# One table of sums with matched neighbouring columns in a graph network kernel

### What does this kernel compute?

```python
def _L1_gnn_ref(x, edge_index, W1, b1, W2, b2, Wl, bl):
    row, col = (edge_index[0], edge_index[1])
    n, d = x.shape
    xc = x[row]
    xn = x[col]
    h = jax.nn.relu(xc @ W1[:d] + xn @ W1[d:] + b1)
    mask = jax.nn.sigmoid(h @ W2 + b2)[:, 0]
    seg_sum = jax.ops.segment_sum(mask, row, num_segments=n)
    w = mask / (seg_sum[row] + 1e-09)
    agg = jax.ops.segment_sum(w[:, None] * xn, row, num_segments=n)
    deg = jax.ops.segment_sum(jnp.ones_like(mask), row, num_segments=n)
    out_emb = jnp.where((deg > 0)[:, None], 0.5 * x + 0.5 * agg, x)
    return jax.nn.relu(out_emb @ Wl + bl)
...
h = jnp.maximum(_layernorm(x, axis=-1), 0.0)
x = x + _L1_gnn_ref(h, edge_index, L1_gnn_W1, L1_gnn_b1, L1_gnn_W2, L1_gnn_b2, L1_gnn_Wl, L1_gnn_bl)
```

### What was edited?

There is one table. Two neighbouring columns, even and odd, form a pair. VectorE also compares the odd column's keys with the even column's, and TensorE adds the odd column's matching messages to the even column's sums in a second product; an odd edge with a match in its own column or in the even one goes to a spare row. GpSimd issues the two adds of a pair one behind the other, and ahead of a pair it waits until all earlier adds have landed; two picks follow a pair in place of one after each add. The table has 128 more spare rows. `nodes_out` loads the one table, and `attention` zeroes one table.

```diff
-                for table in sums:
-                    sp.dma_start(table[bass.ds(c * (P * EC), P * EC), :].rearrange("(p j) f -> p (j f)", p=P),
-                                 zeros[:, :]).then_inc(zeroed, 16)
+                sp.dma_start(sums[bass.ds(c * (P * EC), P * EC), :].rearrange("(p j) f -> p (j f)", p=P),
+                             zeros[:, :]).then_inc(zeroed, 16)
...
+            sp.dma_start(sums[P * T:P * T + P, :], zeros[:, 0:AGG]).then_inc(zeroed, 16)
...
-            def add(c, b, j):
-
-                wait_apart(pool, k.pool_past, added[j % 2], 16 * (PER * c + j // 2))
-                pool.indirect_dma_start(sums[j % 2][:, :], bass.IndirectOffsetOnAxis(at_out[b][:, j:j + 1], 0),
-                                        out[b][:, j, :], None, compute_op=ALU.add).then_inc(added[j % 2], 16)
+            def add_two(c, b, j):
+
+                wait_apart(pool, k.pool_past, added, 16 * (EC * c + j))
+                for i in (j, j + 1):
+                    pool.indirect_dma_start(sums[:, :], bass.IndirectOffsetOnAxis(at_out[b][:, i:i + 1], 0),
+                                            out[b][:, i, :], None, compute_op=ALU.add).then_inc(added, 16)
 
             def chunk(c, b, ahead=True):
 
                 if ahead:
                     wait_apart(pool, k.pool_past, ready, c + 3)
                     pick(b, 0)
+                    pick(b, 1)
                 wait_apart(pool, k.pool_past, v_kept, NV * c + NV)
                 wait_apart(pool, k.pool_past, to_done, c + 1)
-                for j in range(EC):
-                    add(c, b, j)
-                    if ahead and j + 1 < EC:
-                        pick(b, j + 1)
+                for j in range(0, EC, 2):
+                    add_two(c, b, j)
+                    if ahead and j + 2 < EC:
+                        pick(b, j + 2)
+                        pick(b, j + 3)
...
-                        ins = v.scalar_tensor_tensor(out=same[b][:, j, :], in0=ps_r[:, i * P:(i + 1) * P],
-                                                     scalar=keys[b][:, j:j + 1], in1=k.upto[:, :],
-                                                     op0=ALU.is_equal, op1=ALU.mult, accum_out=cnt[b][:, j:j + 1])
+                        v.scalar_tensor_tensor(out=same[b][:, j, :], in0=ps_r[:, i * P:(i + 1) * P],
+                                               scalar=keys[b][:, j:j + 1], in1=k.upto[:, :],
+                                               op0=ALU.is_equal, op1=ALU.mult, accum_out=cnt[b][:, j:j + 1])
+                    for i in range(1, n, 2):
+                        j = j0 + i
+                        ins = v.scalar_tensor_tensor(out=cross[b][:, j // 2, :], in0=ps_r[:, (i - 1) * P:i * P],
+                                                     scalar=keys[b][:, j:j + 1], in1=k.ones[:, :],
+                                                     op0=ALU.is_equal, op1=ALU.mult, accum_out=cross_cnt[b][:, j:j + 1])
                     ins.then_inc(r_kept, 1)
...
+            for b in range(2):
+                v.memset(cross_cnt[b][:, :], 0.0)
+            for j in range(EC):
+                v.tensor_scalar(spill[:, j:j + 1], k.trash[:, :], float(P * (j % 2)), None, op0=ALU.add)
...
-                v.tensor_scalar(once[:, :], cnt[b][:, :], 1.0, None, op0=ALU.is_equal)
-                v.tensor_scalar(less[:, :], keys[b][:, :], k.trash[:, :], None, op0=ALU.subtract).then_inc(step, 1)
+                v.tensor_tensor(all_cnt[:, :], cnt[b][:, :], cross_cnt[b][:, :], op=ALU.add)
+                v.tensor_tensor(less[:, :], keys[b][:, :], spill[:, :], op=ALU.subtract).then_inc(step, 1)
                 at(2)
+                v.tensor_scalar(once[:, :], all_cnt[:, :], 1.0, None, op0=ALU.is_equal).then_inc(step, 1)
+                at(3)
                 v.tensor_tensor(to_f[:, :], once[:, :], less[:, :], op=ALU.mult).then_inc(step, 1)
                 if after:
                     match(c + 1, 1 - b)
-                at(3)
+                at(4)
                 if not (isinstance(c, int) and c < 2):
-                    for table in range(2):
-                        v.wait_ge(added[table], 16 * PER * (c - 1))
-                v.tensor_scalar(at_out[b][:, :], to_f[:, :], k.trash[:, :], None, op0=ALU.add).then_inc(to_done, 1)
+                    v.wait_ge(added, 16 * EC * (c - 1))
+                v.tensor_tensor(at_out[b][:, :], to_f[:, :], spill[:, :], op=ALU.add).then_inc(to_done, 1)
...
-                        ins = pe.matmul(ps_v[(NV * b + g) % 2][:, i * AGG:(i + 1) * AGG], same[b][:, j + i, :], msg[:, j + i, :], start=True, stop=True)
+                        into = ps_v[(NV * b + g) % 2][:, i * AGG:(i + 1) * AGG]
+                        two = (j + i) % 2 == 0
+                        ins = pe.matmul(into, same[b][:, j + i, :], msg[:, j + i, :], start=True, stop=not two)
+                        if two:
+                            ins = pe.matmul(into, cross[b][:, (j + i) // 2, :], msg[:, j + i + 1, :], start=False, stop=True)
...
-                    sp.dma_start(total[coming.buf][0:p, 0:n, :], coming.rows(sums[0], slice(0, AGG))).then_inc(half_in[coming.buf], 16)
+                    sp.dma_start(total[coming.buf][0:p, 0:n, :], coming.rows(sums, slice(0, AGG))).then_inc(sum_in[coming.buf], 16)
...
-        @block.gpsimd
-        def _(pool):
-            def body(coming):
-                p, n = coming.parts, coming.tiles
-                wait_apart(pool, k.pool_past, half_in[coming.buf], 16 * (coming.turn + 1))
-                pool.dma_start(total[coming.buf][0:p, 0:n, :].rearrange("p j f -> p (j f)"),
-                               coming.rows(sums[1], slice(0, AGG)).rearrange("p j f -> p (j f)"),
-                               accum_op=ALU.add).then_inc(summed[coming.buf], 16)
-
-            node_chunks(pool, body, lead=0, buffers=NB_OUT)
...
-    sums = [scratch(f"sums{i}", [P * T, AGG]) for i in range(2)]
+    sums = scratch("sums", [P * T + P, AGG])
```

More of the change, by code:

```diff
@@ L901, in _ @@
             store_h(ECHUNKS - 1, 1)
-            wait_apart(sp, k.sp_past, zeroed, 16 * 2 * ECHUNKS)
+            sp.dma_start(sums[P * T:P * T + P, :], zeros[:, 0:AGG]).then_inc(zeroed, 16)
+            wait_apart(sp, k.sp_past, zeroed, 16 * (ECHUNKS + 1))
             for b in range(2):
@@ L1285, in messages @@
     same = [m.sb(f"me_same{i}", [P, EC, P]) for i in range(2)]
+    cross = [m.sb(f"me_cross{i}", [P, EC // 2, P]) for i in range(2)]
     cnt = [m.sb(f"me_cnt{i}", [P, EC]) for i in range(2)]
+    cross_cnt = [m.sb(f"me_cross_cnt{i}", [P, EC]) for i in range(2)]
+    all_cnt = m.sb("me_all_cnt", [P, EC])
+    spill = m.sb("me_spill", [P, EC])
     once = m.sb("me_once", [P, EC])
@@ L1302, in messages @@
     picked = m.sems("me_picked", 2)
-    added = m.sems("me_added", 2)
+    added = m.sem("me_added")
     ready, set_up, ends_in, keep_in, scanned = (m.sem("me_indices"), m.sem("me_set_up"), m.sem("me_ends_in"),
@@ L1310, in messages @@
         m.sem("me_v_done"), m.sem("me_v_kept"), m.sem("me_out_free"))
-    STEPS = 3 + NT
-    PER = EC // 2
-    assert NT % 2 == 0
+    STEPS = 4 + NT
+    assert NT % 2 == 0 and TG % 2 == 0 and EC % 2 == 0 and N + 2 * P <= P * T + P
     def chunks_but_last(eng, body):
@@ L1361, in _ @@
             chunk(ECHUNKS - 1, 1, ahead=False)
-            for b in range(2):
-                wait_apart(pool, k.pool_past, added[b], 16 * PER * ECHUNKS)
+            wait_apart(pool, k.pool_past, added, 16 * EC * ECHUNKS)
         @block.sync
@@ L1440, in chunk @@
                                            op1=ALU.mult).then_inc(step, 1)
-                at(3 + NT)
+                at(4 + NT)
                 v.tensor_reduce(logit[:, :], z[:, :, :], AX.X, ALU.add).then_inc(dotted, 1)
@@ L1476, in chunk @@
                 if not (isinstance(c, int) and c < 2):
-                    for table in range(2):
-                        act.wait_ge(added[table], 16 * PER * (c - 1))
+                    act.wait_ge(added, 16 * EC * (c - 1))
                 for g, (j, n) in enumerate(vgroups):
@@ L1545, in nodes_out @@
     x_in = m.sems("no_x_landed", NB_OUT)
-    half_in = m.sems("no_half_landed", NB_OUT)
-    summed = m.sems("no_summed", NB_OUT)
+    sum_in = m.sems("no_sum_landed", NB_OUT)
     stored = m.sems("no_stored", NB_OUT)
@@ L1630, in scales @@
                     v.tensor_scalar(s[0:p, 2, 0:n], s[0:p, 2, 0:n], 1.0 / D, None, op0=ALU.mult).then_inc(moments, 1)
-                    v.wait_ge(summed[ch.buf], 16 * (ch.turn + 1))
+                    v.wait_ge(sum_in[ch.buf], 16 * (ch.turn + 1))
                     v.tensor_scalar(s[0:p, 8, 0:n], a[0:p, 0:n, D], 1e-9, 2.0, op0=ALU.add, op1=ALU.mult)
```

### Where does the old version spend its time?

One profiled execution on the slowest core, in us unless ns is written; L12 is line 12 of the kernel. 1 busy time (PEld: TensorE's weight loads), 2 busy tenths in 40 slices (PEclk: granted clock), 3 DMA queues, 4 the chain that ended last, 5 costly groups with the idle time before them and its releaser, 6 DMA issues. The chain is left out here.

```text
span 3332.1 us, 35181 instructions
## 1 busy us (share of the span) xinstructions
PE 1309.3 (39%) x7862; PEld 1193.9 (36%) x7862; DVE 2029.2 (61%) x6073; ACT 1203.6 (36%) x2743; POOL 2205.3 (66%) x2014
## 2 busy tenths in 40 slices
PE   0778888121112112211243333333233333217666
PEld 0778888121112112211133323332222333216555
DVE  3676776677776777677455444444434444339999
ACT  1777777233333333333222222112122221126665
POOL 3777775577777777777458888888888888830100
PEclk9888888556555655655556666665666666556677
DMA  2688887444544544454224333333333333379997
GB/s 74 244 304 315 296 313 301 163 158 161 168 147 158 172 157 151 157 176 145 83 84 70 64 63 63 53 64 64 64 63 63 63 55 50 40 174 282 288 294 217
DMA packets 272205, 501.53 MB, mean 151 GB/s; under 512 B 40748, under 2 KB 194742, under 8 KB 267156
## 3 DMA queue, kind: packets, MB, share of 16 engines
q1 hardware_dynamic: 153348, 338.24, 28.3%
q0 software_dynamic: 118800, 162.66, 24.8%
HBM read 234.58 MB, written 285.43 MB: 156 GB/s over the span
## 5 line engine op out<-in xcount | busy, mean ns | idle before, releaser
L1336 POOL DMA_INDIRECT sums<-me_out,me_to x392 | 622.8, 1589 | 129.2 <-issue 116.3
L865 POOL DMA_INDIRECT node_pairs<-at_out,put_at x392 | 412.3, 1052 | 145.6 <-issue 119.0
L858 POOL DMA_INDIRECT at_src<-by_src,src_at x392 | 374.0, 954 | 156.6 <-issue 109.1
L605 POOL DMA_INDIRECT dst_rows<-in_x_dram,in_dst_at x392 | 370.2, 944 | 148.3 <-issue 113.7
L1330 POOL DMA_INDIRECT me_prod<-node_pairs,me_at x392 | 385.5, 983 | 123.1 <-issue 117.4
L1060 PE MATMUL at_ps_t<-ident,at_h 128*128 128x128 f32 x392 | 102.4, 405 | 830.5 <-ACT at_h L1041 738.0
L1060 PEld LDWEIGHTS at_ps_t<-ident,at_h 128*128 128x128 f32 x392 | 72.3, 212 | 846.4 <-ACT at_h L1041 846.1
L1517 PE MATMUL me_ps_q<-w_dst,me_turned 128*128 128x128 f32 x784 | 142.0, 345 | 458.3 <-DVE me_prod L1435 458.3
L1517 PEld LDWEIGHTS me_ps_q<-w_dst,me_turned 128*128 128x128 f32 x784 | 130.7, 255 | 468.5 <-issue 465.5
L1429 DVE TENSOR_SCALAR me_to<-me_to_f,trash 128x14 int32<-128x14 f32 x28 | 6.6, 235 | 429.4 <-DMA sums<-me_out,me_to 429.4
L1387 DVE SCALAR_TENSOR_TENSOR me_same<-me_ps_r,me_keys,upto 128x128 f32<-128x128 f32 x392 | 115.2, 348 | 226.8 <-PE me_ps_r L1495 226.8
(11 more groups left out here) (258 smaller groups left out, 4538.7 us busy)
## 6 DMA issues: line engine op xcount, KB each, us to landing
sums<-zeros SPq DMA_DIRECT2D x56, 910.0 KB, 5.6
node_pairs<-pair_rows SPq DMA_DIRECT2D x39, 1280.0 KB
at_dst<-by_dst SPq DMA_DIRECT2D x28, 924.0 KB, 8.9
by_src<-src_rows SPq DMA_DIRECT2D x39, 660.0 KB
by_dst<-dst_rows SPq DMA_DIRECT2D x39, 660.0 KB
no_total<-sums SPq DMA_DIRECT2D x39, 650.0 KB, 8.1
no_total<-sums POOLq DMA_DIRECT2D x39, 650.0 KB, 9.2
h_rev<-at_h SPq DMA_DIRECT2D x28, 896.0 KB, 3.8
```

Source lines behind the costliest of these rows:

```text
L605: pool.indirect_dma_start(dst_rows[coming.buf][:, j, 0:D], None, x[:, :], bass.IndirectOffsetOnAxis(dst_at[coming.buf][:, j:j + 1], 0)).th ...
L858: pool.indirect_dma_start(src_rows[b][:, j, :], None, by_src[:, :], bass.IndirectOffsetOnAxis(src_at[b][:, j:j + 1], 0)).then_inc(picked[b ...
L865: pool.indirect_dma_start(pairs[:, :], bass.IndirectOffsetOnAxis(put_at[b][:, j:j + 1], 0), out_rows[b][:, j, :], None, bounds_check=N - 1 ...
L1336: pool.indirect_dma_start(sums[j % 2][:, :], bass.IndirectOffsetOnAxis(at_out[b][:, j:j + 1], 0), out[b][:, j, :], None, compute_op=ALU.ad ...
```

### How fast was the old version?

| | |
|---|---|
| time, median of 3 (lowest to highest) | 3337.15 us (3334.47 to 3337.5) |
| time of the profiled execution | 3333.7 us |
| its span in the profile | 3332.1 us |
| busy: GpSimd / VectorE | 2205.3 us (66%) / 2029.2 us (61%) |
| busy: TensorE / ScalarE | 1309.3 us (39%) / 1203.6 us (36%) |
| first to last add of `messages` (start) | 1732.4 to 2942.5 us |
| adds, L1336 | x392, median 1588 ns |
| accumulating loads, L1579 | x40, 34.1 us of GpSimd |

### Faster or slower?

The kernel now needs 2.3% more time.

The time after is 3415.06 us (median of 4 runs, 3408.84 to 3417.01), against 3337.32 us before in the same comparison: ratio 1.0229, 95% interval 1.0212 to 1.0247. The change made the kernel slower by about 78 us. The profiled execution after took 3414.98 us, its span is 3413.3 us.

A forecast was written before the change was run, and what follows sets the result against it. The prediction took GpSimd alone to set the pace of the message stage, and VectorE to be busy 96.9 of 100 us in the node update. It summed 3337 + 25 + 8 + 3 - 10 - 3 = 3360 us, between 3334 and 3394 us.

The forecast's parts named there:

- The tail, where adds stand alone: Last two chunks, adds without picks: nothing covers the landing, a pair costs 5.6 us in place of 3.7 us, +25 us.
- The chunks with picks: 26 chunks of the message stage: a pair has 2.9 us to land, just enough; +8 us for moments when loads crowd queues.
- The new operations on VectorE and TensorE go into idle time: Message stage: the added work on VectorE and TensorE fits into idle time of these engines; no time put on it.
- All instructions stay in place, so nothing to win: 26 chunks with picks: all 28 GpSimd instructions of a chunk stay, only waits that cost nothing go; no gain.
- First chunk: First chunk of the message stage, whose chain runs through VectorE: gets 3 us longer.
- Node update: Node update: VectorE keeps its work, the steady part stays; only the start gains, 8.4 us, with loads around it 10 us.
- Half of the zero stores: Attention stage, DMA share 0.48: half of the zero stores leaves it, taken as 3 us less.

### Why was the prediction wrong?

The main cause of the slower time is the wait ahead of a pair until all earlier adds have landed. With the pairs and all of their matching, but with the wait for the pair before the last one only (and half of the sums left out of the node update), the kernel took 3344.0 us in place of 3415.1 us: 71 us of the 78 us. An add here is GpSimd's accumulating store, a pick its gather, a pair two adds one behind the other. The loss has two main parts, the tail and the chunks with picks; the other terms follow.

- **The tail, where adds stand alone: forecast +25 us, measured +22.6 us.** The step was that nothing covers the landing there. The idle time ahead of a pair is about 2.0 us, a pair takes 5.4 us in place of 3.7 us, and the 28 adds 75.2 us in place of 52.6 us. (The forecast had 5.6 us for a pair; 14 times 1.9 us would be 26.6 us, and its 25 us are 13 times, as nothing follows the last pair.) The Trainium skill, in "DMA: Bandwidth & Descriptors", section "Anatomy of one DMA — SWDGE (gpsimd) path", puts a fixed cost of about 2.0 us on a DMA issued from GpSimd, most of it the receipt of the last write. The traces here are close to it: from the end of a pair's second add it is 1.7 to 1.8 us to its last semaphore update and 2.0 us to the next add's start.
- **The chunks with picks: forecast +8 us, measured +56.5 us. This step failed.** The prediction said that two picks give a pair 2.9 us to land, just enough, and put 8 us on the moments when other loads crowd the queues. It saw the risk and mis-sized it: it took the collision for an occasional one, but it comes at nearly the same place of nearly every chunk. The cover was also shorter than the sum had it: a held-up add of the loop starts 0.83 us after the landing, so 2.9 - 0.83 = 2.1 us are left, where a quiet landing takes 1.7 to 1.9 us. Once per chunk SyncE loads 896 KB of `h`. In the kernel after this load starts 1.3 to 2.4 us after a pair's start at 22 places; the next pair is held up by as much as 2.8 us beyond the gap, and the idle time beyond the gaps sums to 41.1 us in place of 0.7 us. The rest of the 56.5 us is some 14 us of longer instructions (below) and 2.2 us ahead of the tail's first add, where GpSimd waits for VectorE's targets. Cut to 64 KB, the load cost nothing and the kernel took 3373.2 us; kept whole but held back until a pair had landed, so that it started 5.5 us after the pair's start, it cost nothing either (3375.4 us, 1.5 us of idle). On the kernel before the cut changed nothing (3337.6 us). There an add had a pick, an add and another pick as cover, and the load mostly started within 0.8 us of an add's start; which of the two spared it is not shown.
- **"The new operations on VectorE and TensorE go into idle time": true of their own time, and not the whole truth.** With the pair order and the pair wait alone, two tables and no matching, the loads started about 30.8 us after a chunk's first add, 4 to 5 us into a pair, and the idle time in the chunks was only 5.1 us. In the kernel after they start about 34.3 us after it, 1.3 to 2.4 us into a pair. That the longer chain on VectorE and TensorE brings this shift is argued from these two traces. That the moment decides is shown from both sides: the load held back in the kernel after, as said above, took the idle time away, and with two tables and no matching the load moved to 1.55 to 1.8 us after a pair's start (behind two loads of 512 bytes, not run by themselves) brought 39.6 us of idle time and 3421.4 us in place of 3390.0 us.
- **"All instructions stay in place, so nothing to win": nothing was won, but their time did not stay.** In the 26 chunks adds and picks are busy 949.5 us after and 935.2 us before, 14 us more, which no term of the sum had. The pair order and the pair wait alone, without matching, showed the same (951.4 us).
- **First chunk: forecast +3 us, measured +6.0 us.** From first pick to first add it was 46.0 us before, 46.5 us with the pair order and the pair wait but no matching, and 52.0 us with it.
- **Node update: forecast -10 us, measured -9.8 us.** VectorE was as full before as after (96.9 and 97.0 of 100 us), so the fall of the DMA share from 1.03 to 0.67 gained nothing in the steady part, only at the start.
- **Half of the zero stores: forecast -3 us, measured +0.2 us** (1050.0 to 1050.2 us for the attention stage). GpSimd's row of gathers and stores did not get shorter by it.

The direction was right and the size was not: the forecast was +23 us, the measurement +78 us. The tail and the node update came out as forecast and by the mechanism given; the chunks with picks did not.

The Trainium skill, in "DMA: Bandwidth & Descriptors", section "Issuing engines are not separate DMA queues", says that DMAs from SyncE and GpSimd run on the same 16 DMA engines and interleave. The traces here agree: behind a load issued by SyncE GpSimd's pairs landed 3.1 to 4.9 us after their end in place of 1.7 to 1.9 us, with no change in what GpSimd had issued.

### What carries over to other kernels?

A wait that costs nothing says only that its cover is longer than the landing today; before a wait is made stricter, the new cover (here 2.9 us, of which 0.83 us go to the start behind a wait) is to be compared with the landing at its worst, beside the largest transfer that another engine has in flight (here up to 4.9 us), and not with the landing in a quiet stretch (1.7 to 1.9 us). Where a large load and a short-covered wait come in the same loop, they can keep their distance from turn to turn (here 33.6 to 34.8 us after a chunk's first add in the kernel after, 30.3 to 31.4 us with the pair order and the pair wait alone), so a collision comes in nearly every turn or in nearly none, and moving the load by a few us was worth as much as cutting it (3375.4 and 3373.2 us). Work put into idle time may still move such a load.

### What did the runs show of the hardware that was not expected?

- GpSimd's plain semaphore increment, placed behind an add in its program, was raised at 2273.7 us, before that add had started in the profile (2274.14 us), and the load of SyncE that waited for it began 0.2 us ahead of the add. For a mark in time only a landing served here.
- A wait for a landing cost more where it was an instruction of its own. In the loop a held-up add started 0.83 us after the landing, in the tail, with the wait inside the add's instruction, 0.27 us. Where the wait had been over in time, the gap was 0.30 us both ways. For the 21 late landings in the loop of the kernel after the difference sums to about 21 x 0.56 = 12 us of the 41 us of idle time in the chunks with picks, an estimate from these two numbers.
- The order of issue changed the durations of the same instructions. With two adds and then two picks, an add takes 1.62 us behind a pick and 1.58 us behind an add, a pick 1.02 us behind an add and 0.97 us behind a pick; in turn they took 1.59 and 0.98 us. And 25 adds after, the first add of nearly every chunk, took 1.84 to 2.10 us, where before one add in the chunks with picks did. The other runs with pairs had 20 to 25 such slow adds (1.8 us and more), except the two in which SyncE's load came behind small loads; these had two each. What slows them was not isolated.
- A pair whose two adds go into two tables, with a wait on each, took longer in the tail (81.2 us for 28 adds) than one into one table (75.2 us). The landings are alike (1.7 to 1.9 us after the end). With two semaphores one wait is an instruction of its own in the tail too, and within a chunk the next add starts 0.75 us after the landing in place of 0.27 us; over 12 such waits that is 5.8 us of the 6.0 us.
